# One transformer block on one core: reordering the prologue of a software-pipelined attention kernel

**Profiler page.** How to read it: one execution, slowest core, us unless ns; L and a number is a source line. 1 busy time by engine, 2 the same in 40 slices (tenths; PEclk the granted TensorE clock), 3 DMA queues, 4 the chain that set the end, 5 groups by cost and what they waited for, 6 DMA issues and landing times.

```text
span 702.6 us, 12949 instructions
## 1 busy us (share of the span) xinstructions
PE 503.7 (72%) x3759; PEld 301.7 (43%) x3759; DVE 465.4 (66%) x1244; ACT 286.4 (41%) x510; POOL 385.8 (55%) x514
## 2 busy tenths in 40 slices
PE   1738869897998998999999988420024998897500
PEld 1213535554554554555555534210012677675400
DVE  6569646878779787788687721668774565451177
ACT  1430427565666664666666574110000332222122
POOL 4390136566385474664755446198007577777554
PEclk9988989999999999999999998755555999999955
DMA  7078722513416225144251010401001222222544
GB/s 214 0 180 218 207 69 47 154 22 77 131 24 141 72 47 155 21 92 129 43 141 39 3 38 1 136 15 7 0 0 43 68 77 84 80 85 76 160 120 120
DMA packets 68502, 58.63 MB, mean 83 GB/s; under 512 B 13824, under 2 KB 61824, under 8 KB 68160
## 3 DMA queue, kind: packets, MB, share of 16 engines
q1 hardware_dynamic: 65376, 51.42, 28.5%
q0 software_dynamic: 3072, 6.49, 3.1%
HBM read 31.89 MB, written 25.99 MB: 82 GB/s over the span
## 4 chain that ended last, share of the span: by engine, by line
PE 47%; DVE 17%; issue 11%; DMA 8%; SPq 8%; POOL 6%; ACT 2%; DVEq 1%; POOLq 0%; ACTq 0%
PE S L527 9%; PE S L481 7%; PE S L502 6%; PE S L726 4%; PE S L536 4%; PE S L717 4%; PE S L456 3%; PE S L483 3%; SPq L280 2%; DVE rope L1395 2%; SPq L369 2%; DMA den_scr<-Y 2%; POOL acc_scr L1083 1%; PE S L574 1%; DVE nmx L1205 1%
## 5 line engine op out<-in xcount | busy, mean ns | idle before, releaser
L1205 DVE TENSOR_REDUCE nmx<-S 128x1 f32<-128x512 f32 (+3 forms) x352 | 205.4, 631 | 70.2 <-PE S L483 67.8
L781 ACT ACTIVATE PT<-S 128x512 f32<-128x512 f32 x320 | 168.9, 599 | 68.5 <-PE S L502 68.3
L949 POOL TENSOR_SCALAR_AFFINE_SELECT PT<-PT 128x256 f32<-128x256 f32 x256 | 95.1, 410 | 128.2 <-ACT PT L781 128.2
L481 PE MATMUL S<-Kt,Qt 96*128 96x512 bf16 (+3 forms) x512 | 127.8, 309 | 24.5 <-DVE nmx L1205 13.5
L502 PE MATMUL S<-Qt,Kt 98*128 98x512 bf16 (+3 forms) x512 | 94.5, 303 | 15.6 <-issue 7.0
L483 PE MATMUL S<-causal,identb 128*128 128x128 bf16 x512 | 99.0, 224 | 0.0
L1075 POOL DMA_INDIRECT PT<-h_scr,Qt x48 | 50.9, 1061 | 57.8 <-issue 51.9
L527 PE MATMUL S<-PT,V 128*32 128x512 f32 (+3 forms) x1056 | 79.6, 443 | 2.1 <-POOL PT L949 2.1
L481 PEld LDWEIGHTS S<-Kt,Qt 96*128 96x128 bf16 x512 | 50.8, 99 | 69.1 <-DVE nmx L1205 28.6
L502 PEld LDWEIGHTS S<-Qt,Kt 98*128 98x128 bf16 x512 | 42.9, 99 | 52.4 <-issue 17.0
L1083 POOL DMA_INDIRECT acc_scr<-PT,Qt x48 | 48.7, 1015 | 19.4 <-issue 13.1
(11 more groups left out here) (192 smaller groups left out, 738.6 us busy)
## 6 DMA issues: line engine op xcount, KB each, us to landing
qk_scr<-parts SPq DMA_DIRECT2D x32, 192.0 KB, 2.8
Qt<-qk_scr SPq DMA_DIRECT2D x32, 192.0 KB, 3.2
Kt<-qk_scr SPq DMA_DIRECT2D x32, 192.0 KB, 3.5
qk_scr<-parts SPq DMA_DIRECT2D x32, 128.0 KB, 2.8
acc_scr<-RB SPq DMA_DIRECT2D x16, 256.0 KB, 3.6
V<-in_w SPq DMA_DIRECT2D x16, 256.0 KB, 3.3
h_scr<-h SPq DMA_DIRECT2D x9, 256.0 KB, 3.6
X<-in_x SPq DMA_DIRECT2D x8, 256.0 KB, 4.7
```

Source lines behind the costliest of these rows:

```text
L481: pe.matmul(bank[:, e * w:e * w + w], Qt[0:TROWS, par, g % 2, g // 2, P * qt:P * qt + P], Kt[0:TROWS, par, g // 2, 0:w], start=True, stop= ...
L781: act.activation(o, bank if k < 2 else bank.rearrange("p (h n) -> p h n", h=2), ACT.Exp, scale=SCALE)\
L949: pool.affine_select(out=blocks, in_=blocks, compare_op=ALU.is_ge, fill=0.0, base=0, pattern=[[0, 2], [1, P]], channel_multiplier=-1).then ...
L1205: dve.tensor_reduce(nmx[:, hf, qt, o + 1 - heads:o + 1], S[:, EXP_BANKS + n % MAX_BANKS, 0:heads * w].rearrange("p (e n) -> p e n", e=head ...
```

**Timings so far.**

- median of 3 runs: 704.53 us
- profiled execution: 704.37 us, its span 702.60 us
- TensorE busy: 503.7 us (72%)
- VectorE busy: 465.4 us (66%)
- GpSimd busy: 385.8 us (55%)
- ScalarE busy: 286.4 us (41%)
- DMA queue of SP: 65,376 packets, 51.42 MB, 28.5% of 16 engines' time
- chain that ended last, by engine: PE 47%, DVE 17%, issue 11%, DMA 8%, SP's queue 8%, POOL 6%, ACT 2%

**Computes.**

```python
mod = (silu(c) @ wmod).reshape(8, 6, 1, 128)
sa, ca, ga, sb, cb, gb = mod[:, 0], ..., mod[:, 5]
ga, gb = (2*(g >= 0) - 1) * maximum(abs(g), 0.25)          # for each of the two gates
h = layernorm(x) * (1 + ca) + sa
x = x + ga * attention(h)       # q, k, v = h @ W.T + b; 16 heads of 8; rope; causal softmax; @ Wo.T + bo
h = layernorm(x) * (1 + cb) + sb
x = x + gb * moe(h)             # 8 experts, top 2, capacity 768 rows each: gather, gelu MLP 128-512-128,
                                # weight, scatter-add into zeros, layernorm
```

**Modification.** It touches the prologue and, in SP's program, the last body.

- Order on VectorE: the norm of batch 0 goes ahead of silu, statistics of batch 1 ahead of the `modT` columns, the norm of batch 1 ahead of the ropes of batch 0; `scb` goes behind these ropes. TensorE transposes batch 0 ahead of the modulation's matmuls.
- Banks: in batch 0 the first three projections use banks 3 to 5, which are otherwise for the maxima, without a wait for a bank; the fourth uses bank 6.
- ScalarE splits q before k, issues three of the twelve writes of batch 0's parts from its own queue, and clears V behind them. The ones of `Kt` are now set by POOL for both halves.
- POOL clears `Qt` in two halves, the first as its second instruction, the other behind batch 1's last part, with `PT` behind that.
- VectorE splits batch 1's k behind the third head's maxima, and no longer waits for all clears ahead of the first.
- SP: the writes of batch 1 go right behind the fills of batch 0, ahead of the wait for all clears; the clears of DRAM become four DMAs from a zero row (`zrow`, one row of 136 columns read over and over) in the last body, behind the write-back of the denominators. The wait ahead of body 0 goes; the one in POOL's tail stays.

```diff
@@ SP: body, prologue
                 den_back(i)
+                if not m:
+                    zero_scratch()
...
+            def zero_scratch():
+
+                for half_at in (BASE, BASE + SECOND):
+                    sp.dma_start(acc_z[:, half_at // P:(half_at + NTOK) // P, :], zrow[:, 0:D].unsqueeze(1).to_broadcast([P, NTOK // P, D]))\
+                        .then_inc(s["scratch_zero"], 16)
+                for first, end in ((0, BASE), (BASE + NTOK, NROWS)):
+                    sp.dma_start(h2_scr[first:end, :].rearrange("(n p) f -> p n f", p=P),
+                                 zrow[:, :].unsqueeze(1).to_broadcast([P, (end - first) // P, ROW])).then_inc(s["scratch_zero"], 16)
+
+            write_parts(0, 0, 0)
+            write_parts(0, 0, 1, halves=(0,))
             sp.wait_ge(s["rows_cleared"], 1)
             fill(0, 0, 0, None)
             fill(0, 0, 1, None)
+            for k in range(2):
+                write_parts(1, 1, k)
             sp.wait_ge(s["cleared"], NCLEAR)
+            sp.wait_ge(s["ones_set"], 3)
...
-            clear_sums(0, 0, NTOK // P)
-            for k in range(2):
-                write_parts(1, 1, k)
             max_out(0, 0)
             max_rows(0, 0, 0)
+            sp.wait_ge(s["rows_cleared"], 2)
             fill(1, 1, 0, None)
-            clear_sums(1, 0, NTOK // P)
...
-            sp.wait_ge(s["scratch_zero"], 16 * NSCRATCH)
@@ TensorE
-                misc = take_bank(PROJ_BANK[n], "rope_sb", 4 * b + n + 1)
+                if n < MAX_BANKS and isinstance(b, int) and b == 0:
+                    misc = S[:, EXP_BANKS + n, :]
+                else:
+                    misc = take_bank(PROJ_BANK[n], "rope_sb", 4 * b + n + 1)
...
             pe.wait_ge(s["first_in"], 48)
+            turn_x(0)
             pe.wait_ge(s["silu_steps"], 4)
...
-            turn_x(0)
@@ ScalarE
+            part1(0, 0)
+            part2(0, 0)
+            part1(0, 1)
+            turn_x(1, 1)
+            part2(0, 1)
+            act.wait_ge(s["parts_sb"], 2)
+            for part, first, n in ((0, 3, 2), (0, 0, 3), (0, 5, 1)):
+                act.dma_start(qk_scr[0, 1, 1, first:first + n].rearrange("s r t -> r s t"), parts[64:P, 1, 0:n, :]).then_inc(s["parts_out"], 16)
             act.activation(V[:, :, :, :].rearrange("p a n c -> p (a n c)"), cst[:, TABLES:TABLES + 1].to_broadcast([P, 4 * QT * H * 16]),
                            ACT.Copy, scale=0.0).then_inc(s["V_zero"], 1)
...
             mod_rows(0)
-
-            act.activation(Kt[TROWS:P, 1].rearrange("p j t -> p (j t)"), cst[TROWS:P, TABLES:TABLES + 1].to_broadcast([P - TROWS, PAIRS * T]),
-                           ACT.Identity, scale=0.0, bias=1.0).then_inc(s["cleared"], 1)
@@ POOL
             clear(half[:, :], -0.5)
+            clear_rows(0)
             pool.wait_ge(s["cleared"], 1)
             rstd_first(0, 0, 1)
-            pool.memset(Qt[:, :, :, :, :].rearrange("p a h j t -> p (a h j t)").bitcast(U32), 0).then_inc(s["rows_cleared"], 1)
...
+            pool.memset(zrow[:, :], 0.0).then_inc(s["ones_set"], 1)
+            pool.wait_ge(s["ones_set"], 1)
+            for par in range(2):
+                pool.memset(Kt[TROWS:P, par].rearrange("p j t -> p (j t)").bitcast(U32), TWO_ONES).then_inc(s["ones_set"], 1)
+                pool.wait_ge(s["ones_set"], par + 2)
             rope_sum(1, 0)
-            clear(PT[:, 2:, :, :], 1.0)
             rest1(1, 0)
             part3(1, 0)
+            clear_rows(1)
+            clear(PT[:, 2:, :, :], 1.0)
@@ VectorE
             stats_first(0)
+            norm_first(0, 1)
             c = Chain("silu_steps", 1)
...
-            norm_first(0, 1)
+            dve.wait_ge(s["x1_in"], 16)
+            stats_first(1)
             c = Chain("mod_steps", 0)
...
+            dve.wait_ge(s["hT_ps"], 1)
+            norm_first(1, 2)
             dve.wait_ge(s["w_in"], 16 * NW)
...
             rope_part(0, 2)
             rope_part(0, 3)
-            split_k(0, [3])
+            dve.tensor_copy(scb, sct2[:, :].unsqueeze(2).to_broadcast([P, NB, P])).then_inc(s["scb_sb"], 1)
+            dve.wait_ge(s["x_in"], 16 * (NB - 2))
+            split_k(0, [2, 3])
...
-            split_k(1, [6, 7])
-            clear(Kt[TROWS:P, 0].rearrange("p j t -> p (j t)").bitcast(U32), TWO_ONES)
             dve.wait_ge(s["V_zero"], 1)
             clear(V[:, :, :, HD:HD + 1], 1.0)
+            dve.sem_inc(s["job_free"], MAX_BANKS)
+            for h in range(H - LAG):
+                maxima(0, h)
+                if h == 2:
+                    split_k(1, [6, 7])
+                if h == 7:
+                    split_max(0, 0)
             dve.wait_ge(s["cleared"], NCLEAR)
```

More of the change, by code:

```diff
@@ L271, in wait, with write_parts @@
                 sp.nop(nofuse=True)
-            def write_parts(b, par, t):
+            def write_parts(b, par, t, halves=(0, 1)):
                 wait("parts_sb", 2 * b + t + 1)
-                for hh in range(2):
+                for hh in halves:
                     rows = slice(64 * hh, 64 * hh + 64)
@@ L976, in clear, with clear_rows @@
                 pool.memset(ap, value).then_inc(s["cleared"], 1)
+            def clear_rows(par):
+                rows = Qt[:, par].rearrange("p h j t -> p (h j t)").bitcast(U32)
+                pool.memset(rows, 0).then_inc(s["rows_cleared"], 1)
             clear(half[:, :], -0.5)
+            clear_rows(0)
             pool.wait_ge(s["cleared"], 1)
             rstd_first(0, 0, 1)
[L982 removed]
             rstd_first(1, 1, 2)
@@ L1169, in rope_part @@
                     dve.wait_ge(s["parts_sb"], 2 * b)
-                dve.scalar_tensor_tensor(rope[:, n, :], MISC[PROJ_BANK[n]], bq4[:, n:n + 1], cf["cos" if n % 2 == 0 else "sin"],
+                source = S[:, EXP_BANKS + n, :] if n < MAX_BANKS and isinstance(b, int) and b == 0 else MISC[PROJ_BANK[n]]
+                dve.scalar_tensor_tensor(rope[:, n, :], source, bq4[:, n:n + 1], cf["cos" if n % 2 == 0 else "sin"],
                                          ALU.add, ALU.mult).then_inc(s["rope_sb"], 1)
@@ L1308, in _ @@
             rope_part(1, 3)
-            split_k(1, [6, 7])
-            clear(Kt[TROWS:P, 0].rearrange("p j t -> p (j t)").bitcast(U32), TWO_ONES)
             dve.wait_ge(s["V_zero"], 1)
             clear(V[:, :, :, HD:HD + 1], 1.0)
+            dve.sem_inc(s["job_free"], MAX_BANKS)
[5 more added lines that the diff above has]
+                    split_max(0, 0)
             dve.wait_ge(s["cleared"], NCLEAR)
-            dve.sem_inc(s["job_free"], MAX_BANKS)
             dve.sem_inc(s["x2_sb"], 1)
             dve.sem_inc(s["lg_sb"], 1)
-            for h in range(H - LAG):
-                maxima(0, h)
-                if h == 7:
-                    split_max(0, 0)
             def body(i, par, a=True, m=True):
```

23 lines of the change are left out of this document (6 added, 17 removed).

**Effect.** Faster: a run takes 3.0% less time than it did.

The changed kernel takes 682.76 us (median of 4 runs, 680.37 to 687.15) against 704.22 us for the kernel before on the same chip: a ratio of 0.9703, interval 0.9643 to 0.9763. Two more series of the same kernel gave 683.32 and 682.12. The forecast was 687.1, with a range of 683.0 to 694.5. The direction and the two places were as forecast, but the gain is 21.5 us where the sum had 17.3.

What follows compares the result with a forecast made beforehand. It took the chain of waits before body 0, and body 0's wait for denominators behind SP's DRAM clears, as the bound. Gains of 9.9 at the start and 7.4 in body 0 took 704.4 to 687.1 us; range 683 to 694.5.

Steps and rivals of the forecast that it cites:

- the two places: The start up to the first attention scores, 9.9 us gained, and body 0, 7.4 us gained.
- the sum: Total gain over the kernel: 9.9 us at the start plus 7.4 in body 0, 17.3 us.
- what is late next: Prologue: the first projection then waits for the last of eleven loads, at 12.5 us instead of 17.59.
- the write stream: Prologue: twelve writes of batch 0's parts through DRAM, limited by transfers, 9.8 us from 22.7 to 32.5.
- the clears in body 7: Last body: landed by 433 us, cost nothing; as a rival, under 112 GB/s they cost time, up to 706, chance 0.03.
- the start: Prologue to first attention scores: 63.7 us instead of 73.64, a gain of 9.9.
- I take 38.1, just behind the 37.8 of the reads: Prologue, ahead of the maxima: first scores for the maxima at 38.1 us, first maximum at 38.8 instead of 52.25.
- Body 0 takes what body 2 takes: Body 0: without the denominators' wait it takes 45.3 us instead of 52.67, a gain of 7.4, range 5.9 to 8.9.
- The first rival: Prologue: VectorE's copy of the modulation input falls on POOL's clears, later parts 5 to 6.6 us later, 692.9; chance 0.11.
- The wait in body 0: Rival, body 0: the wait for the denominators stays, only the start is won, 694.5 us; chance 0.08.
- Better than forecast: Rival, from the first projection: TensorE at its upper level and a shorter write stream, 683 us; chance 0.05.

Runs made afterwards that it cites:

- the third series: The changed kernel run again with no edit, against the kernel before: median 682.12 us, ratio 0.9700.
- the first run with the split ahead: The changed kernel with VectorE's split of batch 1's k moved back ahead of the maxima, first series: median 680.36 us, ratio 0.9659 to the kernel before.

**Why the prediction was right, and where it was not.**

**Right: the two places and what is late next.** The first projection waits for the loads (1.81 us for `brb`); the write stream is bound by transfers; the denominators' wait is gone; the clears in body 7 hold nobody: POOL waits 3.12 us for the write-back ahead of them, as before the change, and from 415 to 470 us no engine waits for a transfer. The maxima of the first eight heads no longer waited for SP: it was through with batch 1's parts and `wo` at 55.9 and sent them at 56.84.

**Off: the start, 9.9 forecast and 12.7 measured at the scores.** The mechanism held, and most sizes were put a little too high. The loads landed at 11.70 (8.38 + 3.32), not 12.45. The four projections took 6.48, not 7.2, though q needs only the first two. q's parts were ready at 21.85, not 22.6, but 10.1 us after the first projection as forecast. The stream took 9.2, not 9.8 (9.5 and 9.6 in the other two profiles). The first maximum came at 37.12 instead of 38.8, 1.7 of the 2.8. From there to the scores it took 23.8 and not 24.9: the inserted split is 4.3 instead of 4.7, and the way of the maxima through DRAM, from their store to the scores, takes 4.1 us (56.84 to 60.95) instead of the 4.95 (68.69 to 73.64) of the earlier trace rows. This second effect is missing in the sum. Before, the store ran beside the last writes of batch 1's parts (DMA share 0.97 from 68 to 69 us) and took 2.1 us to the next issue, now 1.5 with nothing beside it. The run that moves the clears alone, in which these writes end earlier too, has 4.2; with the clears put back right ahead of the store the way takes 5.5. The step "I take 38.1, just behind the 37.8 of the reads" was right in kind: TensorE waited for the fourth read, which landed at 36.32 (33.01 + 3.31), 5.2 us after the first was issued where I had 5.3; so what this step has wrong it inherits from the stages ahead of it. Another 0.8 us came between the scores and the value projection, 0.95 us after 1.77, because TensorE was already at its upper level.

**Off: body 0, 7.4 forecast and 9.56 measured.** "Body 0 takes what body 2 takes" was the step that failed. Stretches of the bodies tell why (columns as above): body 0 and body 2 of the kernel before, then body 0 of the changed one.

```profile
75.40:128.10 52.70, 45.51 (x375) 26.55 (x373) 33.04 (x67) 27.67 (x53) 24.37 (x43) 0.92 0.41 106
...
176.10:221.40 45.30, 44.35 (x374) 25.83 (x373) 36.00 (x67) 28.12 (x54) 25.41 (x44) 0.96 0.35 86
```

```profile
61.90:105.00 43.10, 42.37 (x374) 24.73 (x373) 33.93 (x70) 28.06 (x55) 24.31 (x43) 1.00 0.30 72
```

TensorE's idle time in body 0 went from 7.2 to 0.7 us: that is the wait, 6.5 us. Its busy time for the same matmuls went from 45.51 to 42.37, another 3.1, with the granted clock from 0.92 to 1.00. Body 2 has the short idle but a clock of 0.96, and its value projection starts at the slow level (2.02 in the earlier trace rows, 1.11 in body 0 now): 2.0 of the 2.2 us that I missed are its busy time, 44.35 against 42.37. Every kernel here without the wait had 43.11 or 43.12, the one with it 52.56. The sum took no gain from the clock; its range for this step ran from 5.9, for a slow start, to 8.9.

In body 0 of the kernel before, the clock was at 0.50, the lower level, twice: from 74 to about 77 us, behind the 2.77 us in which TensorE waited for the maxima, and from about 94 to 101, in and behind the wait for the denominators. With the clears alone moved TensorE waits 0.86 us for the maxima and the clock stays at 1.00 through the body, so both stretches go with the clears; with the clears put back both return (0.53 from 64 to 75 us, 0.51 from 88 to 95). And body 2 takes the same 43.11 us when it starts at the upper level, as in the profile of the run with all writes on SP (to 196.89):

```profile
153.78 1.11 PE L461 MATMUL S<-wv,hT 128*128 128x128 f32 x8
```

So what failed is the choice of the neighbour's execution, one with a slow start, and not the idea that the two bodies hold the same work.

**Open: bodies 1 to 6.** They were counted as unchanged. That holds in the third series (272.66, against 272.99 before) and misses by 4 us in the first, whose profile so shows 19.5 of 23.1 us. What makes TensorE wait in body 6 in one execution and not in another was not tried.

**The rivals.** The first rival occurred in small, in the first profile alone (the other two have 0.68): the copy of the modulation's input took 1.30 us and not 0.69, but beside POOL's computing op (18.53 to 19.68) and not its eight clears, which came 1.6 us after it; it cost 0.6 of VectorE's time there, and the write stream was unbroken. The wait in body 0 did not stay, and the clears in body 7 ran at 340 GB/s, far above the 112 from which they would have cost time. "Better than forecast" had the time right, but in part by luck. It named TensorE's upper level from the first projection on, and body 0 had that level (2.2 us, and 0.8 ahead of its value projection). The four projections gained little: they took 6.48 us together, where one took 1.12 at 28.25, though the granted clock shows 1.00 in both places. The stream it named was shorter by 0.2 to 0.6 us. It did not name the loads (0.75) and the way of the maxima (0.8), and bodies 1 to 6 lost 4.0 in the first profile. A chance of 0.05 was too little all the same, since most terms of the sum stood on the slow side.

**What to carry to other kernels.**

A prologue's two obstacles hide one another: starting earlier is worth 5.4 us while 19 transfers stand in SP's queue, taking these away is worth 11.4, and both are worth 21. Read for each engine whether a step that others wait for stands in its program behind one that waits itself, as q's second part did on ScalarE. Where work is inserted into a stretch that an engine bounds, look for idle of the same engine ahead of it: here 6 us lay unused ahead of the maxima, and moving the split back there gave the fastest version. And when a stage's new length is read off a neighbour, take one that starts at the same granted clock, not only one with the same code.

**What the runs showed of the hardware that was not expected.**

- One row read over and over is a fast source: the clears from `zrow`, two of them of 2,048 KB, wrote 333 to 341 GB/s, where the old ones of 256 KB wrote 282. Whether the size or the source makes the difference, no run shows.
- POOL's clears hold some VectorE instructions and not others. Beside the 6.96 us of clears of `Qt` the norm (one fp32 tensor and a scalar per row) took 7.53 us instead of 1.11; beside the eight clears from 21.79 to 27.15 us in the changed kernel the sums of two tensors took 0.66 and the ropes 0.75, as without them.
- A POOL op on two tensors does hold a sum. In the first run with the split ahead, VectorE and POOL:

```profile
18.52 0.68 DVE L1311 COPY PT<-sct 128x1024 f32<-128x1024 f32 x1
19.12 1.65 DVE L1189 TENSOR_TENSOR rope<-rope 128x512 f32<-128x512 f32 x1
```

```profile
18.52 1.70 POOL L936 TENSOR_TENSOR rope<-rope,parts 128x512 f32<-128x512 f32 x1 [0.81 <-ACT parts L759]
```

The copy and POOL's op start together here. The copy kept its 0.68, POOL's op took 1.70 instead of 1.15, and the sum ended 0.55 us after it instead of taking 0.68. In the changed kernel POOL came first: its op kept 1.15, and the copy took 1.30.
- Three issues from ScalarE's queue took 2.55 us of that engine, 0.85 each, beside SP's 0.81 (7.30/9) under the same transfers: a DMA moved off SP cost its new engine as much here.
